# Routed experts in 71 tiles of 128 places in place of 39 tiles of 256

### What does this kernel compute?

```python
def _L1_ffn_ref(x, Wg, bg, W1, b1, W2, b2):
    gate_scores = x @ Wg + bg
    _, idx = jax.lax.top_k(gate_scores, K)                     # K = 2 of E = 8
    mask = jax.nn.one_hot(idx, E, dtype=x.dtype).sum(axis=-2)
    h = jax.nn.gelu(jnp.einsum('td,edh->teh', xf, W1) + b1[None], approximate=False)
    y = jnp.einsum('teh,ehd->ted', h, W2) + b2[None]           # 128 -> 256 -> 128
    out = jnp.einsum('ted,te->td', y, mf)
...
x = x + _L1_ffn_ref(_layernorm(x, axis=-1)[None], ...)[0]
```

### What was edited?

A tile is 128 places wide. The number of steps becomes (2 x 4096 + 8 x 127) / 128 = 71. A tile is one load of 128 rows, one transpose, two up products of 128 columns, two down products, two GELUs of 128 columns, one scatter. The number of slots (8), of weight buffers (3) and the order of work on each engine stay. The tail of `sorted` shrinks from 9984 to 9216 rows, and so the blank writes to it from 26 to 24. The table has 71 entries, and its scratch space moves from `values` to `xn`, as it is too large for the former.

```diff
-ROUTED_STEPS = (2 * N + E * (2 * P - 1)) // (2 * P)
+ROUTED_STEPS = (2 * N + E * (P - 1)) // P
+MOST_TILES = N // P
...
-        TAIL_ROWS = 2 * P * ROUTED_STEPS
+        TAIL_ROWS = P * (ROUTED_STEPS + 1)
...
-        filled = buf("filled", [P, E, E * 2])
+        filled = buf("filled", [P, E, MOST_TILES])
...
-                        sp.wait_ge(y_out[u], 32 * (k // LOADS))
-                    sp.dma_start(sorted_rows[:, u, :, :], io["sorted"][bass.ds(start, 2 * P), :].rearrange("(h p) n -> p h n", p=P))\
+                        sp.wait_ge(y_out[u], 16 * (k // LOADS))
+                    sp.dma_start(sorted_rows[:, u, :], io["sorted"][bass.ds(start, P), :])\
                         .then_inc(rows_in[u], 16)
...
                     pool.wait_ge(y_ready, k + 1)
-                    for h in range(2):
-                        nc.gpsimd.indirect_dma_start(
-                            out=io["mixed"][:, :],
-                            out_offset=bass.IndirectOffsetOnAxis(ap=sorted_rows[:, u, h, D:D + 1].bitcast(U32), axis=0),
-                            in_=y[:, u, h, :], in_offset=None, bounds_check=2 * N - 1, oob_is_err=False).then_inc(y_out[u], 16)
+                    nc.gpsimd.indirect_dma_start(
+                        out=io["mixed"][:, :],
+                        out_offset=bass.IndirectOffsetOnAxis(ap=sorted_rows[:, u, D:D + 1].bitcast(U32), axis=0),
+                        in_=y[:, u, :], in_offset=None, bounds_check=2 * N - 1, oob_is_err=False).then_inc(y_out[u], 16)
...
-                    nc.vector.tensor_copy(tokens[:, k % RING, :], ps[:, XT_BANK + k % 2, 0:2 * P]).then_inc(tokens_ready, 1)
+                    nc.vector.tensor_copy(tokens[:, k % RING, :], ps[:, XT_BANK + k % 2, 0:P]).then_inc(tokens_ready, 1)
...
-                    nc.vector.tensor_tensor(y[:, k % LOADS, :, :], ps[:, Y_BANK + k % 2, 0:2 * D].rearrange("p (h d) -> p h d", d=D), bias, ALU.add)\
+                    nc.vector.tensor_tensor(y[:, k % LOADS, :], ps[:, Y_BANK + k % 2, 0:D], current[:, k % WEIGHTS, 2 * F:2 * F + D], ALU.add)\
                         .then_inc(y_ready, 1)
...
-                        nc.scalar.activation(hT[:, k % SLOTS, f, :], ps[:, UP_BANK[f] + k % 2, 0:2 * P], ACT.Gelu,
+                        nc.scalar.activation(hT[:, k % SLOTS, f, :], ps[:, UP_BANK[f] + k % 2, 0:P], ACT.Gelu,
...
-                    for h in range(2):
-                        ins = nc.tensor.transpose(ps[:, XT_BANK + k % 2, h * P:(h + 1) * P], sorted_rows[:, u, h, 0:D], sb["ident"][:, :])
-                    ins.then_inc(rows_turned, 1)
+                    nc.tensor.transpose(ps[:, XT_BANK + k % 2, 0:P], sorted_rows[:, u, 0:D], sb["ident"][:, :]).then_inc(rows_turned, 1)
...
-                        nc.tensor.matmul(ps[:, UP_BANK[f] + k % 2, 0:2 * P], current[:, k % WEIGHTS, f * P:(f + 1) * P],
+                        nc.tensor.matmul(ps[:, UP_BANK[f] + k % 2, 0:P], current[:, k % WEIGHTS, f * P:(f + 1) * P],
...
-                    for h in range(2):
-                        for f in range(FH):
-                            ins = nc.tensor.matmul(ps[:, Y_BANK + k % 2, h * D:(h + 1) * D], hT[:, k % SLOTS, f, h * P:(h + 1) * P],
-                                                   current[:, k % WEIGHTS, F + f * D:F + (f + 1) * D], start=(f == 0), stop=(f == FH - 1))
+                    for f in range(FH):
+                        ins = nc.tensor.matmul(ps[:, Y_BANK + k % 2, 0:D], hT[:, k % SLOTS, f, :],
+                                               current[:, k % WEIGHTS, F + f * D:F + (f + 1) * D], start=(f == 0), stop=(f == FH - 1))
```

More of the change, by code:

```diff
@@ L1123, in gather_nodes @@
         many, expert_of, first = buf("many", [P, E]), buf("expert_of", [P, ROUTED_STEPS]), buf("first", [P, ROUTED_STEPS])
-        passed, passed_many = (values[:, u, :, :].rearrange("p s d -> p (s d)")[:, 0:ROUTED_STEPS * E].rearrange("p (k e) -> p k e", e=E)
+        passed, passed_many = (xn[:, u * TILES // 2:(u + 1) * TILES // 2, :].rearrange("p t d -> p (t d)")[:, 0:ROUTED_STEPS * E].rearrange("p (k e) -> p k e", e=E)
                                for u in range(2))
-        filled = buf("filled", [P, E, E * 2])
+        filled = buf("filled", [P, E, MOST_TILES])
         table, weights = sb["table"], sb["weights"]
@@ L1473, in _ @@
                 ch = fixed
-                ch.link(nc.vector.tensor_scalar(filled[:, 0, 0:2 * E], step[:, 0:2 * E], float(2 * P), None, ALU.mult))
+                ch.link(nc.vector.tensor_scalar(filled[:, 0, :], step[:, 0:MOST_TILES], float(P), None, ALU.mult))
                 for n in range(1, E):
@@ L1477, in _ @@
                 ch.wait()
-                ch.link(nc.vector.tensor_tensor(filled[:, :, :], count[:, :].unsqueeze(2).to_broadcast([P, E, 2 * E]), filled[:, :, :], ALU.is_gt))
+                ch.link(nc.vector.tensor_tensor(filled[:, :, :], count[:, :].unsqueeze(2).to_broadcast([P, E, MOST_TILES]), filled[:, :, :], ALU.is_gt))
                 ch.link(nc.vector.tensor_reduce(many[:, :], filled[:, :, :], AX.X, ALU.add))
@@ L1488, in _ @@
                 ch.link(nc.vector.tensor_tensor(first[:, :], step[:, :], first[:, :], ALU.subtract))
-                ch.link(nc.vector.tensor_scalar(first[:, :], first[:, :], float(2 * P), None, ALU.mult))
+                ch.link(nc.vector.tensor_scalar(first[:, :], first[:, :], float(P), None, ALU.mult))
                 ch.link(nc.vector.scalar_tensor_tensor(out=first[:, :], in0=expert_of[:, :], scalar=float(N), in1=first[:, :],
@@ L1505, in mix_routed_experts @@
         current = room.take(WEIGHTS, EXPERT_WIDTH)
[L1506 to L1509, removed]
+        sorted_rows = room.take(LOADS, ROW)
+        tokens = room.take(RING, P)
+        hT = room.take(SLOTS, FH, P)
+        y = room.take(LOADS, D)
         both = room.take(RING, 2, SUB, D)
@@ L1532, in _ @@
                     u = k % LOADS
-                    start = sp.value_load(table[0:1, 1, k:k + 1], min_val=0, max_val=E * N + (ROUTED_STEPS - 1) * 2 * P)
+                    start = sp.value_load(table[0:1, 1, k:k + 1], min_val=0, max_val=E * N + (ROUTED_STEPS - 1) * P)
                     if k >= LOADS:
-                        sp.wait_ge(y_out[u], 32 * (k // LOADS))
-                    sp.dma_start(sorted_rows[:, u, :, :], io["sorted"][bass.ds(start, 2 * P), :].rearrange("(h p) n -> p h n", p=P))\
+                        sp.wait_ge(y_out[u], 16 * (k // LOADS))
+                    sp.dma_start(sorted_rows[:, u, :], io["sorted"][bass.ds(start, P), :])\
                         .then_inc(rows_in[u], 16)
                 for u in range(LOADS):
-                    sp.wait_ge(y_out[u], 32 * len(range(u, ROUTED_STEPS, LOADS)))
+                    sp.wait_ge(y_out[u], 16 * len(range(u, ROUTED_STEPS, LOADS)))
                 for g in range(GROUPS):
@@ L1587, in keep_outputs @@
                     if k >= LOADS:
-                        dve.wait_ge(y_out[k % LOADS], 32 * (k // LOADS))
-                    bias = current[:, k % WEIGHTS, 2 * F:2 * F + D].unsqueeze(1).to_broadcast([P, 2, D])
-                    nc.vector.tensor_tensor(y[:, k % LOADS, :, :], ps[:, Y_BANK + k % 2, 0:2 * D].rearrange("p (h d) -> p h d", d=D), bias, ALU.add)\
+                        dve.wait_ge(y_out[k % LOADS], 16 * (k // LOADS))
+                    nc.vector.tensor_tensor(y[:, k % LOADS, :], ps[:, Y_BANK + k % 2, 0:D], current[:, k % WEIGHTS, 2 * F:2 * F + D], ALU.add)\
                         .then_inc(y_ready, 1)
@@ L1723 @@
     io["feat"] = nc.dram_tensor("feat_spill", [P, GROUPS, SUB, D], F32).ap()
-    io["sorted"] = nc.dram_tensor("sorted_rows_spill", [E * N + ROUTED_STEPS * 2 * P, ROW], F32).ap()
+    io["sorted"] = nc.dram_tensor("sorted_rows_spill", [E * N + (ROUTED_STEPS + 1) * P, ROW], F32).ap()
     io["mixed"] = nc.dram_tensor("mixed_spill", [2 * N, D], F32).ap()
```

### What did one profiled run look like?

How to read it: one execution, slowest core, us unless ns; L and a number is a source line. 1 busy time by engine, 2 the same in 40 slices (tenths; PEclk the granted TensorE clock), 3 DMA queues, 4 the chain that set the end, 5 groups by cost and what they waited for, 6 DMA issues and landing times. The chain is left out here.

```text
span 874.1 us, 11431 instructions
## 1 busy us (share of the span) xinstructions
PE 701.4 (80%) x3367; PEld 409.7 (47%) x3367; DVE 555.9 (64%) x1508; ACT 480.5 (55%) x704; POOL 194.4 (22%) x230
## 2 busy tenths in 40 slices
PE   1847999999999999999931995669999970987840
PEld 1643444444444444444421894435555540876730
DVE  7785667686767686767766257864556564554424
ACT  1746888888888888888842464132223222333310
POOL 2240000000000000000004422100455355477770
PEclk9978999999999999999965898779999995899985
DMA  4108999999999999887501000040011011333318
GB/s 128 70 1 236 300 254 266 258 261 262 264 258 251 276 247 265 253 256 223 178 7 31 1 0 0 8 121 0 26 38 38 26 37 39 95 103 97 97 47 288
DMA packets 101722, 122.57 MB, mean 140 GB/s; under 512 B 9230, under 2 KB 80146, under 8 KB 101664
## 3 DMA queue, kind: packets, MB, share of 16 engines
q1 hardware_dynamic: 96416, 113.02, 45.5%
q0 software_dynamic: 4544, 8.54, 3.0%
q10 hardware_dynamic: 704, 0.33, 0.1%
HBM read 86.56 MB, written 36.20 MB: 140 GB/s over the span
## 5 line engine op out<-in xcount | busy, mean ns | idle before, releaser
L523 DVE SCALAR_TENSOR_TENSOR probs<-adj,probs 128x1024 f32<-128x1024 int32 x128 | 156.8, 1225 | 106.1 <-ACT probs L496 103.6
L446 PE MATMUL ps<-x,qT 128*128 128x512 f16 x768 | 188.7, 383 | 3.2 <-PEq L181 3.2
L496 ACT ACTIVATE probs<-ps 128x1024 f32<-128x1024 f32 x128 | 131.1, 1024 | 51.8 <-PE ps L446 51.8
L507 ACT ACTIVATE mask<-probs 128x1024 fp8e4<-128x1024 f32 x128 | 134.0, 1047 | 0.0
L458 PE MATMUL ps<-probs,v 128*128 128x512 f32 x256 | 130.7, 592 | 0.0
L1200 PE MATMUL ps<-mask,parts 128*128 128x512 fp8e4 x512 | 116.2, 383 | 7.7 <-DVE parts L1370 7.7
L446 PEld LDWEIGHTS ps<-x,qT 128*128 128x128 f16 x768 | 75.6, 99 | 95.3 <-issue 6.7
L667 POOL TENSOR_TENSOR x<-x,beta 128x512 f32 x8 | 9.8, 1266 | 391.9 <-DVE xn L694 391.9
L529 DVE TENSOR_TENSOR p_lo<-probs,p_hi 128x512 f16<-128x512 f32 x128 | 87.6, 684 | 0.1
L1564 POOL DMA_INDIRECT mixed_spill<-mask x78 | 76.4, 980 | 37.0 <-DVE mask L1591 19.6
L1342 POOL DMA_INDIRECT sorted_rows_spill<-rows,slots x64 | 62.9, 982 | 94.7 <-issue 54.1
(11 more groups left out here) (252 smaller groups left out, 897.7 us busy)
## 6 DMA issues: line engine op xcount, KB each, us to landing
adj<-in_adj SPq DMA_DIRECT2D x128, 512.0 KB, 4.7
sorted_rows_spill<-blank SPq DMA_DIRECT2D x32, 528.0 KB, 6.8
sorted_rows_spill<-blank SPq DMA_DIRECT2D x26, 198.0 KB, 7.5
mask<-sorted_rows_spill SPq DMA_DIRECT2D x39, 132.0 KB, 2.2
mask<-mixed_spill SPq DMA_DIRECT2D x8, 512.0 KB, 5.6
mask<-in_x SPq DMA_DIRECT2D x4, 512.0 KB, 5.7
feat_spill<-mask SPq DMA_DIRECT2D x8, 256.0 KB, 2.0
x_feat<-in_x SPq DMA_DIRECT2D x8, 256.0 KB, 4.7
```

Source lines behind the costliest of these rows:

```text
L446: ins = nc.tensor.matmul(out, qT[:, q_half, j], kT[:, c, k_half * GROUP:(k_half + 1) * GROUP], start=(n == 0), stop=(n == 2))
L496: nc.scalar.activation(probs[:, k % RING, :], ps[:, b:b + 2, :].rearrange("p b n -> p (b n)"), ACT.Exp, scale=1.0 / QK_SCALE ** 2).then_in ...
L507: nc.scalar.activation(mask[:, k * W:(k + 1) * W], probs[:, k % RING, :], ACT.Sign, saturate=False).then_inc(mask_kept, 1)
L523: nc.vector.scalar_tensor_tensor(out=probs[:, k % RING, :], in0=adj[:, k % LOADS, :], scalar=0.0, in1=probs[:, k % RING, :], op0=ALU.is_gt ...
```

### How long did it take before?

| | |
|---|---|
| median of 3 runs | 876.94 us (875.44 to 877.79) |
| profiled execution | 875.81 us |
| its span, first to last instruction | 874.1 us |
| mean granted TensorE clock | 0.913 |
| busy: PE, DVE, ACT, POOL | 701.4, 555.9, 480.5, 194.4 us |
| loads of sorted rows (SP, L1537) | 39, of 132 KB, 2.2 us to landing |
| scatters of results (POOL, L1564) | 78, mean 980 ns each |
| copies of weights (DVE, L1578) | 39, mean 522 ns |

### What was expected?

The prediction took a DVE-PE circle of 1.345 us a tile as the new bound, above POOL's 1.285. First sums, 68 such steps, the last issues and 2.1 us for late transfers gave -4.7 us: 872.2 us, range 866 to 880.5.

### Faster or slower?

New time over old: 0.9954, so close to no change.

The changed kernel takes 873.11 us (median; 871.78 to 873.39), the kernel before 876.94: ratio 0.9954, 95% interval 0.9942 to 0.9966, which makes 4.0 us less (3.0 to 5.1); the two medians lie 3.8 us apart. That is faster, by a little more than the 0.3% that can be told apart, and close to the 872.2 us forecast.

A forecast was written before the change was run, and what follows sets the result against it.

The forecast's parts named there:

- the floor: Routed-expert stage: POOL's 70 gaps of 1.285 us take 89.9 us in place of 98.9, if POOL still sets the pace.
- DVE's fixed 0.82 us from sum to weights copy: DVE's sequencer loads the next expert's number beside the sum, then copies weights: 0.82 us whatever the tile's width.
- The start: Stage's first tiles, PE at the low clock: first sum at 748.35 us (750.72 before), the next at 750.3.
- The circle over two tiles: Hand-overs between DVE and PE, from sum through copies and products: 2.69 us for two tiles, 1.345 a tile.
- Late transfers: Row DMAs landing late in the stage: 6 counted at 0.35 us each, adding 2.1 us.
- The trip: A slot's way from sum through scatter, load and PE: 7.1 us against 8.07 for six tiles, 1.0 us slack.
- The sum: All terms together: last POOL issue at 846.2 us against 850.90, so -4.7 us and 872.2 us in all.
- POOL didn't keep pace: Rival: POOL still sets the pace at 1.285 us an issue, last issue 839.4, time 865.4 us; chance 0.12.
- The clock: Rival: PE falls to the low clock as its gaps grow more frequent, 1.96 us a tile, about 913 us; chance 0.03.
- Copies that fall into POOL's issue: Rival: weights copies on DVE collide with POOL's issues, +0.23 us on 34 copies, 7.8 us, time 880.0; chance 0.10.
- a ring that is too short: Rival: the way through the eight slots averages 9.0 us, giving 1.5 us a tile, time 880.6 us; chance 0.05.
- The rule weighed against the change: Skill's rule that DVE's fast copies and POOL lock each other out: 12 us slower by it; nothing added.

The follow-up runs named there:

- e2: Kernel before (39 tiles of 256), with DVE reading the next weights' table number earlier, behind the previous weights copy: ratio 0.9998 to the kernel before.
- e8: Kernel before (39 tiles), with every table read of DVE made twice, one number unused: ratio 0.9991 to the kernel before.
- e9: Changed kernel (71 tiles) with the table read behind the previous weights copy, four weight buffers and 16 slots: ratio 0.9883 to the kernel before.
- e1: Changed kernel with DVE's table read moved from behind the sum to behind the previous weights copy: ratio 0.9902 to the kernel before.
- e3: Changed kernel with every table read of DVE made twice, one number unused: ratio 1.0197 to the kernel before.
- e7: Changed kernel with one more up product of 128 columns per tile on PE: ratio 1.0034 to the kernel before.
- e4: Changed kernel with 16 slots for sorted rows and results in place of 8: ratio 0.9949 to the kernel before.
- e11: Changed kernel with the table read behind the previous weights copy, three weight buffers and 16 slots: ratio 0.9907 to the kernel before.
- e5: Changed kernel with the table read behind the previous weights copy and four weight buffers, eight slots: ratio 0.9911 to the kernel before.
- e6: Changed kernel with four weight buffers and the early table read placed behind the token copy, eight slots: ratio 0.9935 to the kernel before.
- e10: Changed kernel with four weight buffers, the early table read behind the token copy, and 16 slots: ratio 0.9910 to the kernel before.
- e12: e9 with the weights copied by a two-input maximum of the weights with themselves in place of the plain copy: ratio 0.9886 to the kernel before.

### Why was the prediction right, and where not?

- **POOL paced the kernel before; the floor is 89.9 us for 71 issues.** Right: e2 and e8 change work on DVE there and change no time; e9's stage of 92.55 us comes to within 2.7 us of the floor.
- **DVE's fixed 0.82 us from sum to weights copy, whatever the width.** Right: 0.83, with a sum of 0.29 us in place of 0.42. Where the sum has to wait for DVE's own token copy, the read begins up to 0.1 us ahead of it, and the copy follows the sum by 0.70 (785.09 to 785.79). Token copy and sum take 0.28 and 0.29 (0.29 predicted).
- **The start.** First sum predicted at 748.35, measured 748.31; the second 750.3 and 750.24. The pieces are right, but the match to 0.04 us is luck in part: the stage's first load lies anywhere from 739.8 to 743.2 us in the profiles of these kernels.
- **The circle over two tiles, 2.69 us.** Right as a mechanism (e1, e3 and e7 tell it from POOL's pace and from a round of one engine), mis-sized: 2.77. The term is the up products after a wait, taken as 0.22 + 0.44 = 0.66 and measured at 0.71; the rest is a hundredth of a us at each of the hand-overs. 68 x 0.04 = 2.7 us.
- **Late transfers, 2.1 us: wrong.** PE waited 0.2 us for rows, and 16 slots brought nothing (e4). The trip fits into the slots with its delays. In its place stand the three stops of DVE's sequencer, 1.1 us together. That these are its instruction fetches is only argued: in the trace a packet of an instruction queue begins about 1 us behind each (803.5, 823.3, 843.2), but 13 more such packets fall into the stage.
- **The sum.** Last issue predicted 846.2, measured 848.11: +2.7 from the circle, +1.1 from the stops, -2.1 for the transfers make 1.7 of the 1.9. So the term for late transfers, which stood for something that didn't happen, made up for most of what was left out, and that the total came this close is luck in part. By the ratio 4.0 us were gained where 4.7 was predicted (interval 3.0 to 5.1), while in the profiled pair the last issue came only 2.8 us earlier; the rest isn't placed by one pair, as single executions of the changed kernel alone differ by 1.6 us.
- **The rivals.** POOL didn't keep pace. The clock stayed at 1.00 from 752 to 842 us. Copies that fall into POOL's issue and a ring that is too short did not decide here, but the traces show both once the circle is shorter: copies of 0.669 us in e11, and waits for rows in e5 and e6.
- **The rule weighed against the change.** My place for the copy, 1.04 us behind one issue and 0.31 ahead of the next, came out nearly so: most copies begin 0.95 to 1.11 us behind an issue, and only two of 71 take over 0.55. Where one begins 0.22 to 0.29 ahead of the next issue, that issue takes over 1.03, 1.09 as a rule, in place of 0.97 (27 of 71), in POOL's slack. Nothing was to be added to the circle, as predicted.

### What carries over to other kernels?

When tiles get smaller, list what does not shrink with them (here a table read and a weights copy, 0.83 us from sum to copy) and add it up along the whole circle of hand-overs, not per engine: no engine was full here. Count how many tiles one turn spans; each cost enters by that fraction, on whichever engine it lies. And when the bound is moved, expect the next ones at a few hundredths of a us per tile: reading the index a tile earlier was worth 4.6 us, 16 slots alone nothing that can be told, and both with a fourth weight buffer (not run by itself) 6.2 us, of the 8.75 that the longer spacing had taken.

### What did the runs show of the hardware?

**Plain copies and POOL's issue.** In e1, e9, e10 and e11, a weights copy that begins 0.52 to 0.78 us into an issue ends 1.29 us after that issue began, where the issue itself is not lengthened: it is held until 0.79 and then takes its 0.50. One that begins at most 0.51 us into an issue is not held; but where it begins 0.37 to 0.51 into it, the issue ends 0.12 behind the copy and takes up to 1.12 us (e1, e9, e10). An issue that begins while a copy runs is lengthened by what is left of the copy, less about 0.12 us: 1.23 us with 0.38 left, 1.09 with 0.25 left. The Trainium skill ("SBUF — State Buffer", section "Who interferes with whom") has the one that starts first keep the other out for its whole instruction. The issues that wait for a running copy agree. The copies don't: they were never held past 0.79 of an issue of 0.97, and not at all when they began early in one. Nor do the issues that were lengthened by a copy begun after them. The same section of the Trainium skill says that an operation with two SBUF inputs contends with GpSimd instructions that read SBUF, not with those that only write it. e12 agrees as far as it shows: issues were lengthened where such an operation was already running when they began, and the operation itself was never held (0.82 us).

**A read of a number into DVE's sequencer** takes 0.63 us from one to the next (0.30 of it the load, e3); the load runs beside DVE's own work, but the instructions behind it wait. Of 15 loads that begin in the first tenth of a us of one of POOL's issues, eight take 0.43 to 0.46 us and seven 0.30 to 0.31 (the change's profile; the longest at 790.5 and 820.1 us).
